# Mixture of experts in tiles of 128 rows: tokens stationary, all split weights kept in SBUF, weighted rows added to the stored input by accumulating scatters

## What was changed

The tile has 128 rows, and there are 39 tiles, whatever the routing; rows that pad a tile name tokens of their own, with weight 0, so no token stands twice in a tile. The gathered rows, transposed, are now the stationary operand of gate and up together (one bank of 512 columns), and the product of silu and up is transposed by TensorE for down. All eight experts' weights are split once, high and low, and stay in SBUF (192 KB a partition); the tile's expert is picked by a register. x no longer stays in SBUF: it is stored to the output before the experts run. The combine weight of each row is found by three more one-hot products, ScalarE applies it as it evicts the down product, and GpSimd adds the tile's rows to the output in DRAM with an indirect accumulating transfer. Each of those is issued after the one before has landed. The space for GpSimd's descriptors is set to 8192 bytes.

```diff
-ROWS = 256
+ROWS = P
 NTILE = (2 * B * S + NE * (ROWS - 1)) // ROWS
+GU_W, WROW = DT * 2 * FE, DT * 2 * FE + FT * D
+NCOL = NPC + NE
...
+    w_hi = buf(pd, "expert_hi", [P, NE, WROW], FP32R)
+    pw = ExitStack()
+    w_raw = [buf(pw, f"expert_raw{i}", [P, WROW], FP32) for i in range(NE)]
+    pw.close()
+    w_lo = buf(pd, "expert_lo", [P, NE, WROW], FP32R)
...
+            if bp:
+                load_group(NG, 0)
+                sp.wait_ge(s_yadd[1], LEAD + 2 * NG * 2)
+                for b in range(2):
+                    store_x(b)
+            with sp.Fori(bp, NG) as g:
...
+            if b < 2:
+                store_x(2 + b)
...
-        with sp.Fori(0, NTILE) as t:
-            for h in range(2):
-                sp.wait_ge(s_yrow[h], LEAD + t + 1)
-                sp.dma_start(expert_rows[bass.ds(t * ROWS + h * P, P), :], yrow[h][:, :]).then_inc(s_yst[h], 16)
...
+        def expert_lo(e):
+            s = NE - 1 - e
+            wait_alone(pool, s_whi, e + 1, s_passed)
+            G.tensor_tensor(w_lo[:, s, :], w_raw[s][:, :], F32R_AS_F32(w_hi[:, s, :]),
+                            ALU.subtract).then_inc(s_wlo_p, 1)
...
+            wait_alone(pool, s_cw, 1, s_passed)
+            step(1, G.tensor_scalar(combine[:, :], topw[:, :, :].rearrange("p c j -> p (c j)"), gates[:, 3:4], MOE_SCALE,
+                                    ALU.mult, ALU.mult))
+            step(2, G.tensor_copy(cpart[0][:, :], combine[:, :]))
+            step(3, G.tensor_tensor(combine[:, :], combine[:, :], cpart[0][:, :], ALU.subtract))
+            step(4, G.tensor_copy(cpart[1][:, :], combine[:, :]))
+            step(5, G.tensor_tensor(combine[:, :], combine[:, :], cpart[1][:, :], ALU.subtract))
+            step(6, G.tensor_copy(cpart[2][:, :], combine[:, :]))
+            wait_alone(pool, s_hott, 1, s_passed)
+            for i in range(3):
+                ins = G.tensor_tensor(hot_w[:, :, i, :], hot_t[:, 0:NPC, :],
+                                      cpart[i][:, :, None].broadcast_to([P, NPC, NTILE]), ALU.mult)
+            ins.then_inc(s_hotw, 1)
...
+        def scatter(t, i, k, first=False):
+            wait_alone(pool, s_yrow, LEAD + t + 1, s_passed)
+            if not first:
+                wait_alone(pool, s_sc[1 - i], 16 * k, s_passed)
+            G.tensor_copy(scur[i][:, :], row_tok[:, bass.ds(t, 1)]).then_inc(s_scur, 1)
+            wait_alone(pool, s_scur, t + 1, s_passed)
+            G.indirect_dma_start(out_rows, bass.IndirectOffsetOnAxis(ap=scur[i][:, 0:1], axis=0), yrow[i][:, :], None,
+                                 bounds_check=B * S - 1, compute_op=ALU.add).then_inc(s_sc[i], 16)
+        expert_lo(0)
+        expert_lo(1)
+        pool.wait_ge(s_out, 16 * B)
+        row_weights()
         pool.wait_ge(s_plan, 1)
+        pool.wait_ge(s_xst, 16 * B)
         gather(0, 0, 0, early=True)
         gather(1, 1, 0, early=True)
+        expert_lo(3)
         gather(2, 0, 1)
+        gather(3, 1, 1)
+        scatter(0, 0, 0, first=True)
+        gather(4, 0, 2)
+        expert_lo(5)
+        def slot(t0, pair=0):
+            scatter(pair * 2 + t0 - 1, (t0 - 1) % 2, pair + t0 // 2)
+            gather(pair * 2 + t0 + 3, (t0 + 3) % 2, pair + (t0 + 3) // 2)
+        for t in range(2, FLAT):
+            slot(t)
+        loops = (NTILE - 3 - FLAT) // 2
+        with pool.Fori(0, loops) as pair:
             for i in range(2):
+                slot(FLAT + i, pair)
+        for t in range(FLAT + 2 * loops, NTILE + 1):
+            if t + 3 < NTILE:
+                slot(t)
+            else:
+                scatter(t - 1, (t - 1) % 2, t // 2)
+        for i in range(2):
+            pool.wait_ge(s_sc[i], 16 * ((NTILE + 1 - i) // 2))
...
-                    G.indirect_dma_start(back[i][c][:, :], None, expert_rows,
-                                         bass.IndirectOffsetOnAxis(ap=pcur[i][:, c:c + 1], axis=0),
-                                         bounds_check=NTILE * ROWS - 1).then_inc(s_back[i], 16)
...
+        expert_hi(0)
         act.wait_ge(s_lc, 1)
         A.activation(pe_[:, :, :], lg[:, :, :], ACT.Exp).then_inc(s_lexp, 1)
+        act.wait_ge(s_xst, 16 * B)
+        for e in range(1, 4):
+            expert_hi(e)
...
+        def rows_out(t0, pair=0):
+            t = pair * 2 + t0
+            act.wait_ge(s_dy, t + 1)
+            if t0 == 0:
+                act.wait_ge(s_wrow, 1)
+            if t0 >= 2:
+                act.wait_ge(s_sc[t0 % 2], 16 * (pair + t0 // 2))
+            A.activation(yrow[t0 % 2][:, :], ps[:, 6 + t0 % 2, :], ACT.Copy, scale=wrow[:, bass.ds(t, 1)]).then_inc(s_yrow, 1)
         act.wait_ge(s_plan, 1)
+        act.wait_ge(s_hotw, 1)
+        expert_hi(4)
         hi_rows(0)
+        silu(0)
         hi_rows(1)
+        act.wait_ge(s_winv, 1)
+        expert_hi(5)
+        silu(1)
+        hi_rows(2)
+        hi_gated(0)
+        expert_hi(6)
...
+            silu(t0 + 1, pair)
+            hi_rows(t0 + 2, pair)
+            rows_out(t0 - 1, pair)
+            hi_gated(t0, pair)
+        for t in range(1, FLAT):
+            slot(t)
+            if t == 1:
+                expert_hi(7)
...
+        wait_alone(dve, s_out, 16 * B, s_passed)
+        V.tensor_tensor(hot_t[:, :, :], iota_b[:, None, 0:NTILE].broadcast_to([P, NCOL, NTILE]),
+                        posqb[:, :, None].broadcast_to([P, NCOL, NTILE]), ALU.is_equal).then_inc(s_hott, 1)
+        V.tensor_tensor(hot_r[:, :, :], iota_b[:, None, :].broadcast_to([P, NCOL, P]),
+                        posrb[:, :, None].broadcast_to([P, NCOL, P]), ALU.is_equal)
+        dve.wait_ge(s_hott, 1)
+        V.tensor_scalar(hot_q[:, :, 1, :], hot_t[:, :, :], iota_p[:, :], None, ALU.mult)
+        V.tensor_tensor(hot_q[:, :, 0, :], hot_t[:, :, :], colj[:, :, None].broadcast_to([P, NCOL, NTILE]),
                         ALU.mult).then_inc(s_hot, 1)
...
-        def lo_gate_up(t, i):
-            e = dve.value_load(tile_e[0:1, bass.ds(t, 1)], min_val=0, max_val=NE - 1)
-            for k, (hi, lo, src) in enumerate(((gwh[i], gwl[i], g_raw), (uwh[i], uwl[i], u_raw))):
-                dve.wait_ge(s_guhi, 2 * t + k + 1)
-                V.tensor_tensor(lo[:, :, :].rearrange("p n f -> p (n f)"),
-                                src[:, bass.ds(e, 1), :, :].rearrange("p e n f -> p (e n f)"),
-                                F32R_AS_F32(hi[:, :, :].rearrange("p n f -> p (n f)")), ALU.subtract).then_inc(s_gulo, 1)
...
+        expert_lo(2)
+        dve.wait_ge(s_winv, 1)
+        ch.link(V.tensor_copy(wsum[:, :], ps[:, 7, 2 * NTILE:3 * NTILE]))
+        ch.link(V.tensor_tensor(wsum[:, :], wsum[:, :], ps[:, 7, NTILE:2 * NTILE], ALU.add))
+        V.tensor_tensor(wrow[:, :], wsum[:, :], ps[:, 7, 0:NTILE], ALU.add).then_inc(s_wrow, 1)
         lo_rows(0)
+        gated(0)
         lo_rows(1)
+        expert_lo(4)
+        def slot(t0, pair=0):
+            gated(t0 + 1, pair)
+            lo_rows(t0 + 2, pair)
+            lo_gated(t0, pair)
+        for t in range(FLAT):
+            slot(t)
+            if t in (2, 4):
+                expert_lo((6, 7)[t // 2 - 1])
...
+        for k in range(NCOL):
+            mm = T.matmul(ps[:, 2, 0:2 * NTILE], hot_r[:, k, :], hot_q[:, k, :, :].rearrange("p c q -> p (c q)"),
+                          start=(k == 0), stop=(k == NCOL - 1))
+        mm.then_inc(s_inverted, 1)
+        pe.wait_ge(s_hotw, 1)
         for k in range(NPC):
+            mm = T.matmul(ps[:, 7, 0:3 * NTILE], hot_r[:, k, :], hot_w[:, k, :, :].rearrange("p c q -> p (c q)"),
                           start=(k == 0), stop=(k == NPC - 1))
+        mm.then_inc(s_winv, 1)
+        def slot_reg(t):
+            return pe.value_load(slot_of[0:1, bass.ds(t, 1)], min_val=0, max_val=NE - 1)
+        def turn_rows(t0, pair=0):
+            i = t0 % 2
+            pe.wait_ge(s_gat[i], (pair + t0 // 2) * 16 + 16)
             for d in range(DT):
+                mm = T.transpose(ps[:, i, d * P:(d + 1) * P], xg[i][:, d * P:(d + 1) * P], ident[:, :])
+            mm.then_inc(s_gT, 1)
+        def gate_up(t0, pair=0, expert=None):
+            i, t = t0 % 2, pair * 2 + t0
+            s = slot_reg(t)
+            if expert is not None:
+                if expert in BY_POOL:
+                    pe.wait_ge(s_wlo_p, BY_POOL.index(expert) + 1)
+                else:
+                    pe.wait_ge(s_wlo_v, BY_VECTOR.index(expert) + 1)
+            def weights(of, d):
+                return of[:, bass.ds(s, 1), d * GLU:(d + 1) * GLU].rearrange("p o f -> p (o f)")
+            pe.wait_ge(s_gxh, t + 1)
+            for d in range(DT):
+                T.matmul(ps[:, 2 + i, :], gxh[:, d, :], weights(w_hi, d), start=(d == 0), stop=False)
+                T.matmul(ps[:, 2 + i, :], gxh[:, d, :], weights(w_lo, d), start=False, stop=False)
+            pe.wait_ge(s_gxl, t + 1)
+            for d in range(DT):
+                mm = T.matmul(ps[:, 2 + i, :], gxl[:, d, :], weights(w_hi, d), start=False, stop=(d == DT - 1))
+            mm.then_inc(s_gu, 1)
```

(253 more changed lines are left out.)

241 lines of the change are left out of this document (86 added, 155 removed).

## What the kernel has to compute

```python
B, S, D = 4, 512, 512        # 2048 tokens, E = 8 experts, TOP_K = 2, F_E = 256, SCALE = 4
router_in = norm_w * (xf * jax.lax.rsqrt(var + EPS))
probs = jax.nn.softmax(router_in @ router_w.T, axis=-1)
topw, topi = jax.lax.top_k(probs, TOP_K)
topw = topw / jnp.sum(topw, axis=-1, keepdims=True)
cw = jnp.zeros((T, E)).at[jnp.arange(T)[:, None], topi].add(topw)
g = jnp.einsum('td,edf->tef', flat, gate_w)
u = jnp.einsum('td,edf->tef', flat, up_w)
a = jax.nn.silu(g) * u
expert_out = jnp.einsum('tef,efd->ted', a, down_w)
y = jnp.einsum('ted,te->td', expert_out, cw) * SCALE
x = x + jnp.tanh(g_ffn[1]) * y      # flat is the layer norm of x
```

## The kernel as it stood

| what | us |
|---|---|
| median of 3 runs | 1799.44 (1796.72 to 1799.64) |
| span of the profiled execution | 1798.4 |
| TensorE busy | 1489.4 |
| VectorE busy | 1120.4 |
| ScalarE busy | 831.5 |
| GpSimd busy | 594.1 |
| median of an indirect gather of the expert rows, issue to landing | 4.0 |

### One profiled run, no edit

One profiled execution on the slowest core, in us unless ns is written; L12 is line 12 of the kernel. 1 busy time (PEld: TensorE's weight loads), 2 busy tenths in 40 slices (PEclk: granted clock), 3 DMA queues, 4 the chain that ended last, 5 costly groups with the idle time before them and its releaser, 6 DMA issues.

```text
span 1798.4 us, 25132 instructions
## 1 busy us (share of the span) xinstructions
PE 1489.4 (83%) x7606; PEld 1180.9 (66%) x7606; DVE 1120.4 (62%) x2438; ACT 831.5 (46%) x1527; POOL 594.1 (33%) x621
## 2 busy tenths in 40 slices
PE   1458787788999999999879999999999763999960
PEld 1235555566777777777657777777777533999950
DVE  6887776545566666666666666565666666555524
ACT  1445444445454544445445545454545352666630
POOL 1133433333333233333313233323332101554436
PEclk9669898999999999999989999999999975999985
DMA  4201000010000000010000000000000191333327
GB/s 163 94 24 35 24 12 1 16 41 30 18 29 12 29 17 29 12 55 18 30 12 19 12 29 18 29 12 17 29 12 0 39 336 36 105 109 114 117 89 250
DMA packets 60427, 93.11 MB, mean 52 GB/s; under 512 B 4176, under 2 KB 33360, under 8 KB 60384
## 3 DMA queue, kind: packets, MB, share of 16 engines
q1 hardware_dynamic: 54144, 72.14, 11.7%
q0 software_dynamic: 6240, 20.45, 4.0%
HBM read 72.12 MB, written 20.45 MB: 51 GB/s over the span
## 4 chain that ended last, share of the span: by engine, by line
PE 58%; DVE 22%; issue 9%; POOL 5%; ACT 3%; DMA 2%; DVEq 0%; POOLq 0%; SPq 0%; ACTq 0%
PE ps L1672 15%; PE ps L1674 15%; PE ps L1673 15%; DVE masked_scores L1334 5%; PE ps L1833 3%; PE ps L1695 3%; PE ps L1684 2%; POOL wq_lo L556 2%; DVE probsT_lo L1367 2%; DMA back<-expert_rows,back_index 1%; PE ps L1962 1%; ACT oT_hi L929 1%; PE ps L1649 1%; DVE oT_lo L1383 1%; DVE stats L1051 1%
## 5 line engine op out<-in xcount | busy, mean ns | idle before, releaser
L645 POOL TENSOR_SCALAR probs<-probs,row_sum_inv 128x512 f32<-128x512 f32 x256 | 175.9, 694 | 497.9 <-DVE row_sum_inv L1355 497.9
L917 ACT ACTIVATE probsT_hi<-ps 128x512 fp32r<-128x512 f32 x256 | 150.7, 589 | 247.1 <-PE ps L1833 246.1
L890 ACT ACTIVATE probs<-masked_scores,neg_max 128x512 f32<-128x512 f32 x256 | 185.5, 724 | 53.0 <-DVE neg_max L1338 44.9
L1334 DVE CUSTOM_DVE_ANT_0 masked_scores<-ps,penalty 128x512 f32<-128x512 f32 x256 | 174.9, 683 | 46.2 <-PE ps L1674 33.7
L1367 DVE TENSOR_TENSOR probsT_lo<-ps,probsT_hi 128x512 fp32r<-128x512 f32 x256 | 176.0, 688 | 5.5 <-ACT probsT_hi L917 3.0
L1833 PE MATMUL ps<-ident,probs 128*128 128x128 f32 x1024 | 155.7, 275 | 1.6 <-DVE probsT_lo L1367 1.0
L1833 PEld LDWEIGHTS ps<-ident,probs 128*128 128x128 f32 x1024 | 125.9, 141 | 40.4 <-DVE probsT_lo L1367 9.5
L1383 DVE TENSOR_TENSOR oT_lo<-ps,oT_hi 128x512 fp32r<-128x512 f32 x64 | 44.2, 691 | 148.7 <-ACT oT_hi L929 148.7
L1397 DVE SCALAR_TENSOR_TENSOR x_tok<-ps,y_gate,x_tok 128x512 f32<-128x512 f32 x128 | 96.1, 750 | 64.3 <-PE ps L1674 62.5
L1672 PE MATMUL ps<-kT_hi,qT_hi 128*128 128x512 f32 x256 | 111.6, 436 | 23.1 <-POOL wq_lo L556 16.2
L1672 PE MATMUL ps<-probsT_hi,v_hi 128*128 128x512 f32 x256 | 111.8, 437 | 14.3 <-DVE probsT_lo L1367 14.1
(11 more groups left out here) (301 smaller groups left out, 3863.0 us busy)
## 6 DMA issues: line engine op xcount, KB each, us to landing
expert_rows<-expert_rows SPq DMA_DIRECT2D x46, 256.0 KB, 2.1
wq_raw<-in_L_xattn_Wq SPq DMA_DIRECT2D x16, 512.0 KB, 3.3
wo_raw<-in_L_xattn_Wo SPq DMA_DIRECT2D x16, 512.0 KB, 3.4
x_tok<-in_x SPq DMA_DIRECT2D x4, 1024.0 KB, 6.5
gate_up<-in_fside_BxS2xS SPq DMA_DIRECT2D x4, 1024.0 KB, 5.3
gate_raw<-in_L_ffn_gate_w SPq DMA_DIRECT2D x8, 512.0 KB, 8.1
up_raw<-in_L_ffn_up_w SPq DMA_DIRECT2D x8, 512.0 KB, 9.0
down_raw<-in_L_ffn_down_w SPq DMA_DIRECT2D x8, 512.0 KB, 8.9
```

The lines of the kernel that those rows point to most:

```text
L645: ins = G.tensor_scalar(pr[h][:, i, :], pr[h][:, i, :], rinv[h][:, i:i + 1], 1.0, ALU.mult, ALU.mult)
L890: A.activation(pr[h][:, i, :], sm[i][:, :], ACT.Exp, bias=nbias[h][:, i:i + 1], scale=SCALE, accum_out=rsum[h][:, i:i + 1]).then_inc(s_exp ...
L917: A.activation(pTh[:, i, :], ps[:, 2 + i % 2, :], ACT.Copy).then_inc(s_pth, 1)
L1334: V.tensor_tensor_reduce(out=sm[i][:, :], in0=ps[:, i % 2, :], in1=pen[:, bl, :], scale=1.0, scalar=-3.0e38, op0=ALU.add, op1=ALU.max, acc ...
```

## On the chip

Slower: a run takes 12.1% more time than it did.

The kernel with the change took 2017.15 us (median of 4 runs, 2012.8 to 2020.97), the one before 1798.37 us beside it. The ratio is 1.1214, 95% interval 1.1193 to 1.1235: 12% slower. The span of the profiled execution is 2011.0 us.

The account below looks back on a forecast made before the run. The prediction took the scatter chain on GpSimd, not TensorE, as the limit: 1516 us to the first gather, 18 to the first scatter, 234 for 39 tiles and 5 for a split sum to 1773 us, range 1735 to 1832.

Parts of the forecast that it names:

- So 6.0 us a tile, above TensorE's 4.9: 39 take 234 us.: Expert tiles: each takes the scatter chain's 6.0 us, the larger of two candidates, so 39 tiles take 234 us.
- TensorE's work of 4.9 us a tile: Expert tiles: 18 matmuls of 512 columns, 4.1 us, with six transposes about 4.9; 190 us for 39 tiles.
- the chain of scatters of 6.0: Expert tiles on GpSimd: each scatter waits for the one before; 4.8 us plus 1.2 for the add in DRAM.
- first scatter: Start of the scatter chain: expected some 18 us after the first gather, itself expected near 1516 us.
- that split: Among the scatters: one GpSimd split of 3072 elements, 7.2 us, was to hold the scatters up by about 5.
- The rival named as the strongest: Scatter landing: 6 us or more instead of 4.7, chain 7.3 us a tile, time 1824 us; no separate chance given.
- 1.2 for the add: Scatter landing: reading, adding and writing DRAM, estimated without a row at 1.2 us above a gather's 3.5.
- The tail's removal: After the expert tiles: the 57.4 us of gathering rows back, adding and storing was to go.
- The head: Ahead of the first gather: GpSimd's added work was to delay it about 10 us, to near 1516 us.
- The three weighted one-hots: GpSimd ahead of the first gather: three one-hots of 1248 elements, expected to take 8.8 us.

## Afterwards

### Why the prediction was wrong

**The main cause: each gather waited for a down product that waited for the gather before it.** The change puts the gather of tile t+3 behind the scatter of tile t-1 in GpSimd's queue, and the down product of t-1 behind the transposes of t+2 in TensorE's. That is a circle of 12.5 us a tile, of which 3.5 are a gather's landing and 4.1 GpSimd's two index copies, their waits and the scatter's issue. With nothing changed but the gather issued ahead of the scatter, the kernel took 1801.66 us in place of 2017.15, and a tile 6.2 us in place of 12.5.

**The step that failed: "So 6.0 us a tile, above TensorE's 4.9: 39 take 234 us."** The prediction compared two candidates for the pace of the tiles, TensorE's work of 4.9 us a tile and the chain of scatters of 6.0, and took the larger. Both were nearly right. Scatters start 6.19 us apart once the gather is issued first, and a tile takes 5.3 us with TensorE 95% busy when besides the scatters don't accumulate. What was left out is a third candidate, the gather's wait: the sum has no term for it. In the kernel before it cost nothing, for TensorE stood for a gather only once, 7.1 us ahead of the first tile. Issuing the gather ahead of the scatter gave back 215 of the 244 us between the time and the forecast (2017 against 1773). The other 29 are what that kernel takes over the forecast, and they are terms of the sum that were too small. Its first scatter starts at 1547 us and not at 1534: the first gather comes 7 us later than forecast, and the first scatter 24 us after it and not 18. From there it takes 254 us and not 239: the first four steps, with a split of weights on GpSimd between them, take 36.9 us, 12 more than at 6.19 each where 5 were put down for that split, and the pace itself is 0.19 above 6.0.

**The rival named as the strongest, an accumulating scatter that lands in 6 us or more, was the wrong one.** It landed in a median of 4.7 us (4.9 with the gather issued first). The sum had 4.7 too, 3.5 for a gather of the same size and 1.2 for the add, which had no row behind it; that it came out was in part luck. A scatter that only writes lands in 2.8 us, so the add costs 1.9, and the two errors, 0.7 and 0.7, cancel. With nothing changed but the add left out, the kernel took 1987.06 us (one run), 30 less: 0.6 a tile by GpSimd's shorter time between a scatter and the next gather, and some 7 behind the last gather.

**The tail's removal held.** The 57.4 us of gathering back and adding are gone; after the last gather only four scatters are left, in the last 25 us. They start about 6 us apart and not 12.5: no gather stands between them, and each waits for the landing of the one before. With the change as it stands, this is the only place where the prediction's scatter chain sets the pace.

**TensorE's slower clock is a part of the price, not its cause.** TensorE stood idle more than 5 us in each tile for the gather, the granted clock over the tiles was 0.77, and right after the wait the down product's matmuls start 0.43 us apart, which is the lower level, 1.2 GHz. With the gather ahead of the scatter it was 1.00 in the steady tiles, 2.4 GHz, and with plain scatters besides they start 0.23 us apart. By that the four transposes and the down product on the circle took 3.9 us against 2.3 in the kernel with the gather first and plain scatters (0.66 and 1.65), so 1.6 us a tile of the 12.5. At the faster clock the circle would still be some 10.8 us, an estimate from these rows. The Trainium skill's page "TensorE: Matmul & The Clock Gate", Part 1, has a monitor that sets the engine's clock gate by how busy the engine has been, with 1.2 GHz when idle and 2.4 GHz when busy; the granted clocks of 0.77 and 1.00 beside waits for a gather of over 5 us and of 0.5 us on average agree with that.

**The head, the routing ahead of the first gather, was to grow by about 10 us, and that was too small: the first gather was issued at 1520.6 us, not at 1516.** x was finished 4.6 us earlier than before, so counted from there the gather is some 19 us later. The prediction priced GpSimd's new work by itself and put it in front of the first gather. But GpSimd, done with it, stood 2.9 us waiting for VectorE's table of rows: it is VectorE's chain of positions and one-hots that grew. The prediction did not see what GpSimd's work does to that chain, which it overlaps. From the timeline after, GpSimd's split of an expert's weights and a scan on VectorE that takes 0.69 us before:

```profile
1485.33 6.68 POOL L712 TENSOR_TENSOR expert_lo<-expert_raw,expert_hi 128x3072 fp32r<-128x3072 f32 x1 [2.73 <-ACT expert_hi L1022]
```

```profile
1485.41 7.14 DVE L1542 TENSOR_TENSOR_SCAN scan<-keep,total 128x256 f32<-128x256 f32 x1
```

The scan begins 0.1 us after the split and ends 0.5 us after it. In the kernel with the gather issued first the split met another instruction, of 8 elements a partition, which took 0.17 us in the trace of the change as it stands:

```profile
1486.64 6.83 POOL L712 TENSOR_TENSOR expert_lo<-expert_raw,expert_hi 128x3072 fp32r<-128x3072 f32 x1 [1.09 <-ACT expert_hi L1022]
```

```profile
1486.96 6.54 DVE L1533 TENSOR_TENSOR not_chosen_by_first<-chosen 128x8 f32<-128x8 bf16 x1
```

while the scan took 0.68. The one held up changes, the holder does not. Each lies on the chain that the first gather waited for, so 6.4 us of the head's growth are this hold-up. The three weighted one-hots took GpSimd 13.68 us where 8.8 were expected, and the last index one-hot on VectorE beside them 3.85 us in place of 1.69. The Trainium skill's page "SBUF — State Buffer", "Who interferes with whom", says that a VectorE instruction with two SBUF inputs contends with a GpSimd one that reads SBUF. It calls the ports that they share an exclusive lock and says that the order of issue decides who is blocked. These four rows agree: each time the later one ends just after the earlier. No run moved the split, so its share of the total time is read from the traces and not measured. It doesn't explain the 12%: the kernel with the gather issued first carries the same head and is 0.4% slower than before.

**What the change would be worth.** With the gather issued first, the shorter tail is spent on a tile of 6.2 us that the scatters set, and on the longer head: 0.4% slower than before (interval 0.2 to 0.6%). Only with scatters that don't accumulate, which is not the reference's computation, did it come to 1768 us (one run).

### What to carry to other kernels

When a change puts a new consumer (here a scatter) into a queue that also feeds the start of the pipeline (here a gather), write down for each engine the order of its queue for one tile, and follow what each entry waits for until you either leave the tile or come back to where you began. A circle's time over the number of tiles it spans is a bound of the pace as real as the busiest engine. A swap of two entries need not break it: here it made the circle span two tiles, which was enough for the next limit, the scatter chain, to take over. In a page, its sign is a stage where every engine has slack and where the transfer that is waited for lands as fast as ever: then look at when it was issued, and behind what.

### What the runs showed of the hardware that was not expected

An indirect scatter of 128 rows of 2 KB landed 2.8 us after its issue when it only wrote, and 4.7 us when it added in DRAM. With the add GpSimd's instruction took 1.60 us against 1.04, and the index copy behind it 0.71 us against 0.20; from the start of a scatter to the start of the gather behind it that makes 2.65 us against 2.10, as the copy starts before the scatter's instruction ends.

GpSimd and VectorE stood in each other's way in both directions: a VectorE instruction of 0.17 us took 6.54 under a GpSimd split, and GpSimd's index copy of 0.18 us took 3.25 beside VectorE's split of 3.35 us, ahead of the first gather:

```profile
1516.31 3.25 POOL L740 COPY gather_index<-row_token 128x1 int32<-128x1 int32 x1 [2.94 <-DVE row_token L1589]
```

```profile
1516.16 3.35 DVE L1594 TENSOR_TENSOR expert_lo<-expert_raw,expert_hi 128x3072 fp32r<-128x3072 f32 x1
```
